# Second buffer for the expert weights being split, values of the next batch ahead of the small pieces, and other counts for the expert weights' loads

## The edit

The units of raw weights get two buffers and two counters; a unit is loaded two ahead, and its low part and its stores move one step later. On TensorE the values of n+1 come ahead of the pieces, and on ScalarE their keep comes ahead of the pieces' reads. The constants drop 512 repeated columns and come in two loads. In the second stage GpSimd waits for the rows of the first two tiles before it loads the second expert, and before each tile's conditional loads for the landing of all earlier ones. The count that TensorE waits for is worked out by another rule and read one product earlier. The tables for the loads come after the first tile's rows are turned, and ScalarE writes the first contents of ysb instead of VectorE. The renamed offsets of the constants, the semaphores' declarations and two clears of the new table are left out below.

```diff
@@ -180,7 +182,7 @@
         pr = sb("pr", [P, 2, GROUPS, S])
         rsum = sb("rsum", [P, 2, GROUPS])
         heads = sb("weighed_by_head", [P, CH, HPG, T])
-        unit_raw = sb("unit_raw", [P, 512])
+        unit_raw = sb("unit_raw", [P, 2, 512])
         unit = split("unit", [P, 512])
         qxT = split("qxT", [P, CH, GTOK])
...
@@ -342,8 +345,8 @@
 
             def load_unit(w):
                 src = unit_of(w)
-                to = unit_raw[:].rearrange("p (c n) -> p c n", c=2) if w % 12 >= 8 else unit_raw[:]
-                sp.dma_start(to, src).then_inc(s_uraw, 16)
+                to = unit_raw[:, w % 2].rearrange("p (c n) -> p c n", c=2) if w % 12 >= 8 else unit_raw[:, w % 2]
+                sp.dma_start(to, src).then_inc(s_uraw[w % 2], 16)
 
             def store_unit(w):
                 sp.wait_ge(s_ulo, w + 1)
@@ -379,6 +382,7 @@
                                      src[r:r + 1].broadcast_to([DH, KINDS * CH, tokens(c)])).then_inc(s_stin, 16)
 
             load_unit(0)
+            load_unit(1)
             sp.wait_ge(s_pad, 1)
             sp.dma_start(d["xs"][ZERO_ROW:ZERO_ROW + P, :], padrow[:]).then_inc(s_padded, 16)
             for n in range(STEPS):
@@ -390,14 +394,14 @@
                     spread_stats(c)
                 for c in due(n, K_BACK + 1):
                     store_x2(c)
-                for w in units_at(n):
+                for w in units_at(n - 1):
                     store_unit(w)
-                    if w + 1 < UNITS:
-                        load_unit(w + 1)
+                    if w + 2 < UNITS:
+                        load_unit(w + 2)
             sp.wait_ge(s_padded, 16)
 
         def gpsimd(pool):
-            mhalf = m["const"][:, C_MHALF:C_MHALF + GT]
+            mhalf = m["const"][:, S_MHALF:S_MHALF + GT]
 
             def low_ctx(n):
                 pool.wait_ge(s_ch, n + 1)
...
@@ -469,7 +473,7 @@
 
             def low_unit(w):
                 pool.wait_ge(s_uhi, w + 1)
-                pool.tensor_tensor(unit[1][:], unit_raw[:], unit[0][:].bitcast(F32), ALU.subtract).then_inc(s_ulo, 1)
+                pool.tensor_tensor(unit[1][:], unit_raw[:, w % 2], unit[0][:].bitcast(F32), ALU.subtract).then_inc(s_ulo, 1)
 
             def scatter(c, i):
                 pool.wait_ge(s_slot, c + 1)
...
@@ -493,6 +497,8 @@
                     low_ctx(n + 2)
                 if n + 1 < B:
                     masked_q(n + 1)
+                for w in units_at(n - 1):
+                    low_unit(w)
                 if n == 0:
                     q_root(1)
                 for q in q_due(n, Q_STATS, 1):
@@ -513,8 +519,6 @@
                     for c in due(n, K_SCATTER + i):
                         if i < SIZES[c]:
                             scatter(c, i)
-                for w in units_at(n):
-                    low_unit(w)
                 if n == B + K_SCALE:
                     pool.wait_ge(s_attn, B)
                     pool.wait_ge(s_rinv, B)
...
@@ -774,9 +778,9 @@
                 if n == K_STAT + END[0]:
                     pe.wait_ge(s_pool, 80)
                     pe.wait_ge(m["s_wo"], 16 * HPG * GROUPS)
-                pieces(n)
                 if n + 1 < B:
                     values_of(n + 1)
+                pieces(n)
                 if n < B:
                     turn(n)
 
...
@@ -885,9 +889,9 @@
                 act.activation(ew[:, 0:SIZES[c]], dmin[:, 0:SIZES[c]], ACT.Exp).then_inc(s_ew, 1)
 
             def high_unit(w):
-                act.wait_ge(s_uraw, 16 * (w + 1))
+                act.wait_ge(s_uraw[w % 2], 16 * (w // 2 + 1))
                 after(act, s_ust, 2 * 16 * w)
-                act.copy(unit[0][:], unit_raw[:]).then_inc(s_uhi, 1)
+                act.copy(unit[0][:], unit_raw[:, w % 2]).then_inc(s_uhi, 1)
 
             act.wait_ge(s_small, 64)
             act.copy(wq[0][:], wq_raw).then_inc(s_wqh, 1)
...
@@ -922,6 +926,8 @@
                     act.wait_ge(s_pool, 80)
                     act.mul(bka16[:], vecs[:, 4, :], float(D) ** -0.5).then_inc(s_bka, 1)
                     act.wait_ge(s_bka, 1)
+                if n + 1 < B:
+                    keep_v(n + 1)
                 for c in due(n, K_STAT):
                     keep_stats(c, banks(c, n))
                 for c in due(n, K_Z):
@@ -949,13 +955,11 @@
                     route_exp(c)
                 for w in units_at(n):
                     high_unit(w)
-                if n + 1 < B:
-                    keep_v(n + 1)
                 if n < B:
                     keep_prT(n)
 
         def vector(dve):
-            scan = m["const"][:, C_SCAN:C_SCAN + CH * GTOK]
+            scan = m["const"][:, C_SCAN:C_SCAN + GTOK]
 
             def low_k(n):
                 dve.wait_ge(s_kh, n + 1)
...
@@ -1333,14 +1339,18 @@
         def gpsimd(pool):
             pool.wait_ge(m["s_xout"], 16 * NG)
             pool.wait_ge(m["s_wload"], 16 * PARTS)
+            pool.wait_ge(s_xl[0], 16)
+            pool.wait_ge(s_xl[1], 16)
             load_whole(pool, d, m, 1)
-            pool.wait_ge(s_tabled, 2)
+            pool.wait_ge(s_tabled, 3)
+            pool.wait_ge(s_plain, 1)
 
             def table(name, t, top):
                 return pool.value_load(m[name][0:1, bass.ds(t, 1)], min_val=0, max_val=top)
 
             def load_next(t):
                 pool.wait_ge(s_w2, NFH * t + 1)
+                pool.wait_ge(m["s_wload"], 2 * 16 * PARTS + 32 * t)
                 alone(pool, m)
                 for n in ("part", "whole"):
                     count = 1 if n == "part" else PARTS
...
@@ -1420,6 +1430,8 @@
             turn_x(0, 0)
             pe.wait_ge(s_tabled, 1)
             load_slot(0, 0)
+            pe.wait_ge(m["s_wload"], 16 * PARTS)
+            pe.wait_ge(s_tabled, 2)
 
             def pair(J):
                 for u in range(2):
@@ -1427,8 +1439,6 @@
                     if not is_tile(t):
                         continue
                     par = slot_of(u)
-                    need = pe.value_load(need_i[0:1, bass.ds(t, 1)], min_val=64, max_val=128 + 32 * ETILES)
-                    pe.wait_ge(m["s_wload"], need)
                     pe.wait_ge(s_xTk, t + 1)
                     up(t, u, 0, par)
                     if not (isinstance(J, int) and J == 0 and u == 0):
@@ -1439,13 +1449,19 @@
                     up(t, u, 1, par)
                     if is_tile(t + 1):
                         load_slot(t + 1, (u + 1) % 2)
+                        need = pe.value_load(need_i[0:1, bass.ds(t + 1, 1)], min_val=64, max_val=128 + 32 * ETILES)
                     down(t, u, 0, par)
                     turn_h(t, 1)
+                    if is_tile(t + 1):
+                        pe.wait_ge(m["s_wload"], need)
+                        alone(pe, m)
             peeled(pe, PAIRS, pair, 1, 2)
             down(ETILES - 1, U_LAST, 1, slot_of(U_LAST))
 
         def scalar(act):
             pad_tails(act, range(E // 2, E))
+            act.wait_ge(m["s_xout"], 16 * NG)
+            act.copy(ysb[:].rearrange("p u n -> p (u n)"), m["const"][:, 0:2 * D]).then_inc(s_plain, 1)
 
             def high_xT(t, u):
                 act.wait_ge(s_xTmm, t + 1)
...
@@ -1509,36 +1526,38 @@
             done(dve.tensor_tensor(tr[:], tr[:], tv[:], ALU.mult))
             done(dve.tensor_scalar(row_i[:], tr[:], float(ZERO_ROW), None, ALU.add))
             done(dve.tensor_copy(exp_i[:], te[:]))
-            done(dve.tensor_scalar(par_i[:], exp_i[:], 1, None, ALU.bitwise_and))
-
-            done(dve.tensor_tensor(tn[:], tile, tb[:], ALU.subtract))
-            done(dve.scalar_tensor_tensor(out=tn[:], in0=te[:], scalar=2.0, in1=tn[:], op0=ALU.is_ge, op1=ALU.mult))
-            done(dve.tensor_scalar(tn[:], tn[:], 32.0, 64.0, ALU.mult, ALU.add))
-            done(dve.tensor_scalar(more[:], te[:], 1.0, 64.0, ALU.is_ge, ALU.mult))
-            dve.tensor_tensor(need_i[:], tn[:], more[:], ALU.add).then_inc(s_tabled, 1)
+            dve.tensor_scalar(par_i[:], exp_i[:], 1, None, ALU.bitwise_and).then_inc(s_tabled, 1)
 
             done(dve.tensor_scalar(turn_of[:, :, 0], cmp[:, :, 0], -1.0, 1.0, ALU.mult, ALU.add))
             done(dve.tensor_tensor(turn_of[:, :, 1:E], cmp[:, :, 0:E - 1], cmp[:, :, 1:E], ALU.subtract))
-            done(dve.memset(ysb[:], 0.0))
-
-            done(dve.tensor_tensor(ct[:], turn_of[0:1], tl[0:1, :].unsqueeze(1).broadcast_to(sh), ALU.mult))
-            done(dve.tensor_reduce(tn[:], ct[:], AX.X, ALU.add))
-            done(dve.scalar_tensor_tensor(out=more[:], in0=te[:], scalar=float(E - 2), in1=more[:], op0=ALU.is_le, op1=ALU.mult))
-            done(dve.tensor_scalar(more[:], more[:], 1.0 / 64.0, None, ALU.mult))
-            done(dve.scalar_tensor_tensor(out=tr[:], in0=tn[:], scalar=float(PARTS), in1=more[:], op0=ALU.is_ge, op1=ALU.mult))
-            done(dve.tensor_tensor(more[:], more[:], tr[:], ALU.subtract))
```

(70 more changed lines are left out.)

## What the kernel has to compute

```python
def _layernorm(x, axis=-1, eps=1e-05):
    m = jnp.mean(x, axis=axis, keepdims=True)
    v = jnp.var(x, axis=axis, keepdims=True)
    return (x - m) / jnp.sqrt(v + eps)
...
    # _L0_xattn_ref: x (128, 32, 256), context (128, 257, 256), 16 heads of 16
        scores = jnp.einsum('bhtd,bhsd->bhts', q, k) + bias
        weights = jax.nn.softmax(scores, axis=-1)
        attn = jnp.einsum('bhts,bhsd->bhtd', weights, v)
        attn = jnp.transpose(attn, (0, 2, 1, 3)).reshape(B, T, D)
        return attn @ wo
...
    # _L0_attn_ref: pooling by running sums over the 32 rows
        keys_weight = jnp.exp(key_att / jnp.sqrt(jnp.asarray(d_model, h.dtype)))
        keys_weight = keys_weight / jnp.cumsum(keys_weight, axis=1)
        pooled_keys = jnp.cumsum(keys_weight * keys, axis=1)
        return pooled_keys * values
...
    # _L0_ffn_ref: 8 experts, 256 -> 1024 -> 256, top 2 of 8 by gates
        mult, sel = _sparse_mixer_routing(logits)
        w = jnp.sum(mult[:, :, None] * (sel[:, :, None] == jnp.arange(E)[None, None, :]), axis=1)
        h = jax.nn.silu(jnp.einsum('th,ehf->etf', x, w1)) * jnp.einsum('th,ehf->etf', x, w3)
        out = jnp.einsum('etf,efh,te->th', h, w2, w)
...
    x = x + _L0_xattn_ref(_layernorm(x, axis=-1), ctx_1024, ...)
    x = x + _L0_attn_ref(_layernorm(x, axis=-1), ...)
    x = x + _L0_ffn_ref(_layernorm(x, axis=-1), ...)
```

## Where the time went without the edit

| what | us |
|---|---|
| time, median of 3 runs | 1904.18 (1903.09 to 1907.7) |
| the profiled execution: its time | 1905.33 |
| its span in the profile | 1903.2 |
| TensorE matmul busy (PE) | 1695.3 (89%) |
| VectorE busy (DVE) | 1054.8 (55%) |
| ScalarE busy (ACT) | 898.0 (47%) |
| GpSimd busy (POOL) | 971.3 (51%) |
| mean granted TensorE clock | 0.942 |

### One profiled run, no edit

How to read it: one execution, slowest core, us unless ns; L and a number is a source line. 1 busy time by engine, 2 the same in 40 slices (tenths; PEclk the granted TensorE clock), 3 DMA queues, 4 the chain that set the end, 5 groups by cost and what they waited for, 6 DMA issues and landing times.

```text
span 1903.2 us, 44405 instructions
## 1 busy us (share of the span) xinstructions
PE 1695.3 (89%) x12685; PEld 1478.2 (78%) x12686; DVE 1054.8 (55%) x3092; ACT 898.0 (47%) x2198; POOL 971.3 (51%) x1570
## 2 busy tenths in 40 slices
PE   5898999979989999899898629998989898989897
PEld 4788888879788788797787528887878787878786
DVE  4465685876857858867668653333333333333333
ACT  3676776767667667676665212222222222222222
POOL 3577677786876977868868421222222222212122
PEclk8899999999999999999898659999999999999999
DMA  4535344353353453533532551241414232332010
GB/s 151 177 123 141 123 116 137 112 158 106 121 149 102 140 134 123 152 117 118 157 107 92 193 195 37 69 138 32 171 60 146 66 135 98 105 105 98 30 39 10
DMA packets 129105, 218.19 MB, mean 115 GB/s; under 512 B 19208, under 2 KB 82238, under 8 KB 124864
## 3 DMA queue, kind: packets, MB, share of 16 engines
q1 hardware_dynamic: 113888, 140.04, 25.1%
q0 software_dynamic: 14496, 75.81, 11.3%
q10 hardware_dynamic: 576, 0.54, 0.1%
HBM read 664.50 MB, written 74.28 MB: 388 GB/s over the span
## 4 chain that ended last, share of the span: by engine, by line
PE 41%; POOL 15%; issue 14%; DMA 13%; POOLq 7%; SPq 4%; DVE 4%; ACT 1%; DVEq 0%; ACTq 0%
PE p L95 11%; DMA out_x<-ysb,owner 7%; POOLq L1340 5%; PE pk L95 5%; PE py L95 5%; DMA unit_raw<-in_w 4%; PE pv L95 4%; PE ppt L577 3%; POOL ctxT_lo L404 3%; POOL unit_lo L472 3%; PE ppt L566 2%; PE psc L552 2%; POOL qbd_f L414 2%; POOL xs_scratch L479 2%; POOL qbd_hi L414 2%
## 5 line engine op out<-in xcount | busy, mean ns | idle before, releaser
L95 PE MATMUL p<-wbuf,xT_hi 128*128 x1136 | 376.5, 413 | 49.6 <-DMA wbuf<-split_weights 37.0
L802 ACT ACTIVATE pr<-scores_biased,nmax 128x257 f32<-128x257 f32 x512 | 254.9, 501 | 79.5 <-DVE nmax L984 79.5
L95 PEld LDWEIGHTS p<-wbuf,xT_hi 128*128 128x128 f32 x1136 | 211.1, 194 | 103.8 <-issue 66.0
L1574 DVE TENSOR_TENSOR h<-g,p 128x512 f32<-128x512 f32 x142 | 97.7, 688 | 252.1 <-PE p L95 249.2
L95 PE MATMUL p<-wbuf,xT_lo 128*128 x568 | 228.1, 402 | 0.0
L404 POOL TENSOR_TENSOR ctxT_lo<-ctxT_all,ctxT_hi 128x512 fp32r<-128x512 f32 x128 | 165.4, 1292 | 117.7 <-ACT ctxT_hi L787 116.8
L95 PE MATMUL py<-wbuf,hT_hi 128*128 x1136 | 210.6, 283 | 3.8 <-DVE hT_lo L1561 3.7
L984 DVE CUSTOM_DVE_ANT_0 scores_biased<-psc,negbias_all 128x257 f32<-128x257 f32 x512 | 188.2, 423 | 32.3 <-DMA negbias_all<-rb_scratch 14.0
L95 PEld LDWEIGHTS py<-wbuf,hT_hi 128*128 128x128 f32 x1136 | 186.1, 191 | 17.1 <-issue 6.3
L577 PE MATMUL ppt<-prT,v_all 128*64 128x128 f32 x2048 | 152.4, 295 | 50.8 <-ACT prT L808 50.7
L1359 POOL DMA_INDIRECT ysb<-out_x,owner x71 | 72.8, 1026 | 213.1 <-DMA out_x<-ysb,owner 96.0
(11 more groups left out here) (242 smaller groups left out, 4326.5 us busy)
## 6 DMA issues: line engine op xcount, KB each, us to landing
wbuf<-split_weights POOLq DMA_DIRECT2D x71, 6144.0 KB
wbuf<-split_weights POOLq DMA_DIRECT2D x79, 1536.0 KB
ctxT_all<-in_ctxT SPq DMA_DIRECT2D x128, 256.0 KB, 3.5
unit_raw<-in_w SPq DMA_DIRECT2D x96, 256.0 KB, 3.1
split_weights<-unit_hi SPq DMA_DIRECT2D x96, 256.0 KB, 2.1
split_weights<-unit_lo SPq DMA_DIRECT2D x96, 256.0 KB, 2.5
xt<-xs_scratch SPq DMA_DIRECT2D x71, 132.5 KB, 2.1
stat_spread<-stat_scratch SPq DMA_DIRECT2D x56, 128.0 KB, 5.0
```

The source lines that it names most:

```text
L95: mm = pe.matmul(out, stationary[a], moving[b], start=(first and i == 0), stop=(last and i == len(EXACT) - 1))
L802: act.activation(pr[:, n % 2, g, :], sc[:, n % 2, g, :], ACT.Exp, bias=nmax[:, n % 2, g:g + 1], scale=-1.0, accum_out=rsum[:, n % 2, g:g + ...
L1574: dve.tensor_tensor(h[:, hf, :], g[:, hf, :], p3[hf][:], ALU.mult).then_inc(s_gated, 1)
```

## Forecast, written ahead of the run

In-order engines holding each other up were taken to bound the attention stage, and waits for weight loads with slower matmuls after them to cost the expert stage. 1904 - 30 - 50 - 6 = 1818 us, likeliest 1815; range 1775 to 1860.

## Measured

Change in run time: +3.7%.

The changed kernel takes 1974.97 us (1972.24 to 1979.27, 4 runs) against 1905.3 us in the runs beside it: ratio 1.0367, 95% interval 1.0344 to 1.0391. It is slower, where 1815 us was forecast.

The account below looks back on a forecast made before the run.

Parts of the forecast that it names:

- The step that failed: Attention stage: second raw-weight buffer and split one step later remove most of ScalarE's 85.5 us wait and part of TensorE's; about 40 us.
- Values ahead of the pieces: Attention stage: they bring little, that wait being 6.1 us once, and leave next scores waiting for the piece's reading; charged 10 us.
- The mechanism that was named: Attention stage: only the turning of probabilities, about 1 us, lies between a piece and next scores, which wait until it is read.
- The expert stage: Tiles wait only for loads landed earlier; TensorE's 37.0 us of waits and the slower matmuls after them shrink; 50 us gain.
- GpSimd's loop would stay below a tile's time: Expert stage: GpSimd's loop, 9.15 us between gathers, stays just under an undisturbed tile's 9.6 us; its new wait is mostly met.
- Between the stages: Between attention and expert stages: loading the first rows ahead of the second expert's 6 MB saves about 6 us.
- The strongest way to a slower kernel: About 96 piece steps expose 0.7 us of reading; GpSimd bounds the expert stage at about 10.9 us per tile; 1925 us; slower 0.03.

## Looking back

### Why the prediction was wrong in the attention stage and right in the rest

**The main cause.** ScalarE copies each unit of expert weights into a buffer as its high part, GpSimd works out the low part, and SyncE stores both. The change moved the low part of each weight unit and its stores one step later, but left the high part one buffer. ScalarE may not overwrite that buffer before the store has landed, so it waited for stores 155.6 us in 59 waits. The turned probabilities and the next context's high part come behind that copy in ScalarE's order and waited with it. TensorE's wait for the turned probabilities rose from 50.7 to 123.5 us, and the last scores of the attention stage came 129.3 us later: 89 us of it is more idle time of TensorE, and 40 us is longer busy time of the same matmuls, at a granted clock of 0.92 instead of 0.95. With the low part and the stores alone put back into their own step the kernel took 1844.5 us, and with everything left where the change put it but two buffers for the high part (and three context buffers instead of four, to make room), 1829.5 us, against 1975.0 us.

**The step that failed: a second buffer for raw weights and the split one step later were together to save about 40 us.** With 10 us charged for another move, the attention stage was forecast to gain 30 us, and it lost 129.3. The second buffer did save, 19 us; the later split, with one buffer for the high part, cost 130 us: the kernel took 1844.5 us with it undone and 1975.0 us with it. The step looked at one resource, the raw buffer, and took the later split as relief for GpSimd. It didn't ask how long the high part's buffer is now held: from its copy in step n until a store issued late in step n + 1 lands. In the traced case that store was issued at 509.96 us and ScalarE was released at 512.55 us, 2.6 us later. In the kernel before, the store was issued in the unit's own step, right behind the split, and ScalarE's waits there were all put down to the raw load issued behind the store. The Trainium skill, in "DMA: Bandwidth & Descriptors", section "Anatomy of one DMA", puts about 2 us of a transfer down to a fixed part, most of it the receipt that the write has landed; its formula, given for GpSimd's queue, makes an estimate of 2.6 us for 256 KB. The trace agrees for that store, but others took longer: with the split back in its own step, one copy was released 4.9 us after the store's issue (503.59 to 508.44 us).

**A smaller miss in the same term.** With the second raw buffer, but the split and the values in their old places, the last scores came at 1017.5 us where they had been at 1036.7 us: that is the 19 us. ScalarE's wait for raw weights did go (85.5 to 11.2 us), but part of it turned into waits for the stores even with the split in its own step (51.3 us). The later split is no loss in itself: with two buffers for the high part as well, the kernel with the later split (1829.5 us) was 15 us faster than the one with the split in its own step and one such buffer (1844.5 us), and lay within the range of 1775 to 1860 us that was forecast.

**Values ahead of the pieces: charged 10 us, measured 7, and too small to be the cause.** With the stores in their own step the kernel took 1844.5 us with the values ahead and 1837.3 us with them behind; the runs don't overlap, though the intervals of the ratios do. The mechanism that was named, scores that wait until a piece is read, shows 5.3 us in 7 waits of TensorE with the values ahead and none with them behind. With the late stores they helped: 1975.0 us ahead, 1996.1 us behind.

**The expert stage: right, 50 us forecast and 47.2 us measured.** From the first tile's transpose to the end it took 771.4 us before and 724.2 us after. TensorE's 37.0 us of waits for weights are gone, and the granted clock over the stage went from 0.97 to 0.99: the same matmuls took 691.5 us of busy time before and 674.0 us after. That GpSimd's loop would stay below a tile's time held: TensorE was busy 674.0 of the 697.4 us between the first tile's transpose and the last's, and the only wait of GpSimd that is put down to a weight load is 4.0 us, once, at the gathers. How much each of the new rule for the count, the earlier read of it and GpSimd's new waits brought was not tried apart, so that the loads landed in time is shown and by which part is not.

**Between the stages: 6 us forecast, 7.7 us measured.** The first rows landed 2.1 us after their issue, where it had been 8.4 us, with the second expert's 6 MB of weights issued ahead of them, and TensorE's wait for them fell from 22.3 to 14.9 us. The Trainium skill, in "Trainium Kernel Development and Optimization", section "Key Constraints", says that transfers issued from SyncE, ScalarE and GpSimd all run on the same 16 DMA engines and interleave; the two durations agree with it.

**The strongest way to a slower kernel, as it was named, was another one.** It had the reads of the pieces exposed and the expert stage bound by GpSimd, for 1925 us. The kernel came out slower still, by a wait that was in neither, and the range, up to 1860 us, had no room for it. So the chance of 0.03 for slower was far too small for a change that lengthens the life of a buffer.

### What to carry to other kernels

When work is moved later, list each buffer that it reads, and ask for each who writes it next and in which step: the life of a buffer ends when the last reader, here a store, has landed, and a second buffer ahead of the move doesn't help the single one behind it. On an engine that takes its work in order, a wait of 2.6 us in half the steps (155.6 us over 59 waits) delays all that is queued behind it; here it closed a ring over ScalarE, GpSimd and SyncE, and the mean step went from 7.92 to 8.93 us. A wait that a change removes is best followed to the next condition on the same line: the line waited for two things, and the row named only the later one.

### What the runs showed of the hardware

TensorE's granted clock did not follow the sum of its idle time alone. Windows from 110 to 950 us of the changed kernel, of the one with the stores and the values both put back, and of the one with two high buffers:

```profile
110.00:950.00 840.00, 722.62 (x6256) 632.61 (x6255) 559.52 (x1673) 507.94 (x1338) 574.52 (x921) 0.93 0.39 114
```
```profile
110.00:950.00 840.00, 793.18 (x7163) 697.57 (x7158) 611.35 (x1904) 579.55 (x1531) 660.29 (x1059) 0.97 0.45 132
```
```profile
110.00:950.00 840.00, 786.55 (x7153) 686.89 (x7154) 635.58 (x1898) 582.04 (x1530) 662.39 (x1058) 0.99 0.45 131
```

With both put back TensorE waited in this stretch 46.3 us in 21 waits of up to 5.2 us, and the clock was 0.97; with two high buffers 52.5 us in 49 waits of up to 3.8 us, and it was 0.99. Nearly the same number of matmuls (7163 and 7153) then took 793.18 and 786.55 us of busy time. That the waits were shorter and more numerous doesn't explain it by itself: with the low part and stores alone put back TensorE waited 53.1 us in 47 waits of up to 3.6 us, and the clock was 0.97. These are different kernels and no test of the clock alone, and the reason stays open.
